# A recurrent attention layer with a routed feed-forward layer: setup order, step waits, weight loading, group sizes and bias products are changed together

## The chip, the cores and the metric

One core of a Trainium2 chip runs the whole kernel in one launch. The metric is the device time in microseconds (us); lower is better.

## The reference

Eight sequences of 1024 tokens with 128 channels pass through two residual layers, both normalised before and after:

```python
x = x + _layernorm(attn(_layernorm(x)))      # 16 heads of 8, recurrent with decay, chunks
x = x + _layernorm(moe(_layernorm(x)))

# attn: xx = previous token - x; r,k,v,g = (x + xx * maa) @ W.T ; g = gelu(g)
#   per chunk: att = rc @ kc ; yc = att * Wmat @ vc + rc @ state * wb
#   yn = group norm over each head of 8 ; out = (yn * ln_w + ln_b) * g @ Wo.T
# moe:  shared = new_gelu(xf @ Wfc_s + bfc_s) @ Wproj_s + bproj_s
#   gate = the two largest of 8 softmax probabilities, divided by their sum
#   routed = sum over experts of (new_gelu(xf @ Wfc[e] + bfc[e]) @ Wproj[e] + bproj[e]) * gate[e]
```

The two gates of a token add up to 1.

## The kernel before

**Tiles.** The 8192 tokens are 16 tiles of 512 (`TOK`), four chunks of 128 each. Every engine runs the same hand-written loop `for z in SLOTS`; a stage of tile t stands at slot `z = 16 t + Z_...`, so one tile starts every 16 slots. The constants `Z_STATS` to `Z_SCAT` are these places, and the order of the `if` blocks inside a slot is the order on the engine. Engines execute in order and meet through semaphores, so an instruction that waits holds back all that follows on its engine.

**Attention part of a tile.** VectorE (DVE) takes the statistics (`a_stats`), GpSimd (POOL) the inverse root (`a_rstd`), DVE the shift (`nmr`), ScalarE (ACT) normalises (`a_xn`, into `xn` and the high half of `xha`), DVE forms the low half (`a_xl`), SyncE (SP) transposes by DMA (`a_xT`, into `xta`), TensorE (PE) projects (`a_prj`, `a_g`), ACT evicts to `rkv` (`a_ev`), POOL scales (`a_kr`, into `kend` and `rpow`) and forms the eight products `kv` (`a_kv`, p = 0 to 7, a ring of 3 buffers), PE applies the decay matrices `toep` (`a_toep`), DVE multiplies and reduces (`a_prod`), adds (`a_y`) and runs the group norm (`g_chain`, `g_yn`).

**Routed part.** After the output product (`b_o`), the residual (`b_x1`) and the second norm, `b_xl` and `b_xT` make the transposed tile `xTt`. `route` and `place` find the two experts and the place of each token, and POOL scatters the tokens into rows in DRAM (`scatter`, 8 indirect DMAs a tile). Tiles form groups, `GROUP = (2, 4, 5, 4, 1)`. When a group is complete, `blocks` makes its table and SP loads sorted blocks (`x_load`, four DMA transposes into `xX`) for units of four blocks of 128 rows. A unit is `fc` (four steps), `gelu` on ACT, `proj`, `evict` on ACT and `y_store` on SP. A shared unit ("S") stands for each tile, a routed one ("X") where `schedule` puts it: unit m begins at slot 4 m, its products follow at 4 m + 4, its eviction is at 4 m + 8 and its store at 4 m + 9. There are 42 routed and 16 shared units; the last 14 (m = 72 to 85) follow the last shared one. Each group gets `XUNITS` units, 6, 10, 12, 10 and 4, since every expert's rows are rounded up to blocks. When the last unit of a group is stored, POOL gathers the two rows of each token (`gather`, 8 indirect DMAs a tile), DVE adds them (`combine`), ACT squares (`f_sq`), POOL takes the root (`f_rs`), DVE writes (`f_out`) and SP stores (`f_store`). `c_acc` is the load of the shared result.

**Bias of the projection.** `bprow` holds the centred biases of the nine experts, in a high and a low half of `wexp`. `proj` adds the bias as a product with rows of ones (`onesr`) ahead of the four products with `hid`:

```python
mm(o, onesr[0:64, :], row, True, False)
for j in range(J):
    i = mm(o, hid[:, n % 2, j, qs(b)], at_w(PR + j * 2 * C), False, j == J - 1)
```

**Setup and weights.** Ahead of the loop stand the loads, constants and decay matrices. The nine experts' weights are prepared inside the loop, expert i at `PREP0 + PREP_STEP * i` = 4 + 6 i: `w_sub` on POOL, then at +1 `w_bias` on SP (the bias row `bfc` as a DMA of its own) and `w_fc_hi` on ACT, which waits for it, at +2 `w_low` on POOL, at +3 `w_proj` on ACT, at +5 the load of expert i + 2. Zero fills of the rows in DRAM (138 of 256 KB) are spread over the slots of SP.

Of the kernel before, what the change touches and what calls it, by code (L numbers as in the profile page):

```python
# [7 lines left out]
I32 = mybir.dt.int32  # L8
# [6 lines left out]
P = 128  # L15
# [27 lines left out]
GROUP = (2, 4, 5, 4, 1)  # L43
# [15 lines left out]
Z_STATS, Z_RSTD, Z_NMR, Z_XN, Z_XL, Z_XT, Z_EDGE, Z_PRJ, Z_G = 0, 1, 2, 3, 4, 5, 7, 8, 12  # L59
Z_KR, Z_RT, Z_KVM, Z_ST, Z_INT, Z_KV, Z_TOEP, Z_RS, Z_Y = 13, 14, 15, 16, 17, 14, 15, 16, 24  # L60
Z_SQ, Z_GN, Z_YN, Z_YNT, Z_ZT, Z_ZZ, Z_O, Z_OSQ, Z_ORS, Z_X1 = 25, 26, 28, 29, 30, 31, 32, 33, 34, 35
Z_XST, Z_XRS, Z_XN2, Z_XL2, Z_XT2, Z_LG, Z_ROUTE, Z_RANK, Z_PLACE = 36, 37, 38, 40, 41, 44, 45, 46, 47
Z_SCAT = 54
PREP0, PREP_STEP = 4, 6
# [87 lines left out]
def build(nc, x, maa_k, maa_v, maa_r, maa_g, decay, faaaa, wr, wk, wv, wg, wo, ln_w, ln_b,  # L152
          wfc_s, bfc_s, wproj_s, bproj_s, w_router, wfc, bfc, wproj, bproj, out):
    ctx = ExitStack()
    with ctx:
# [42 lines left out]
        tbl = [sb(f"tbl{i}", [1, 2 * BLKMAX], I32) for i in range(2)]  # L198
# [6 lines left out]
        kv = [sb(f"kv{i}", [P, TOK]) for i in range(3)]  # L205
# [44 lines left out]
        def one_row(name, n, dt=F32):  # L250
# [86 lines left out]
        def table(g):  # L337
            return tbl[g % 2][0:1, 0:2 * NBLK[g]].rearrange("p (i f k) -> p i f k", f=2, k=BLK)
# [5 lines left out]
        def _(sp):  # L344
# [11 lines left out]
            sp.dma_start(xd[:, 0, Q:2 * Q, :], xv[:, 0, Q:2 * Q, :]).then_inc(s["x_in1"], 16)  # L356
            sp.dma_start(wrt[:, :], w_router).then_inc(s["rest_in"], 16)
# [7 lines left out]

            def w_load(i):

                e = E if i == 0 else i - 1
                if i >= 2:
                    sp.wait_ge(s["w_lo"], i - 1)  # L370
                    sp.wait_ge(s["w_pr"], J * (i - 1))
                sp.dma_start(w_fc[i % 2], wfc[e] if e < E else wfc_s).then_inc(s[f"w_in{i % 2}"], 16)
                src = wfc[e] if e < E else wfc_s
                sp.dma_start(w_last[i % 2][:, :], src[C - 1:C, :].rearrange("a c -> (a c)").partition_broadcast(P))\
                  .then_inc(s[f"w_in{i % 2}"], 16)
                src = wproj[e] if e < E else wproj_s
                sp.dma_start(w_pr[i % 2].rearrange("p (j c) -> p j c", c=C), src.rearrange("(j p) c -> p j c", p=P))\
                  .then_inc(s[f"w_in{i % 2}"], 16)

            def w_bias(i):  # L380
                e = E if i == 0 else i - 1
                sp.wait_ge(s["w_sub"], i + 1)
                sp.dma_start(w_fc[i % 2][P - 1:P, :], bfc[e:e + 1, :] if e < E else bfc_s.rearrange("(a c) -> a c", a=1))\
                  .then_inc(s[f"w_row{i % 2}"], 16)


# [66 lines left out]

            w_load(0)
            w_load(1)
            for b in range(1, B):
                sp.dma_start(xd[:, b, :, :], xv[:, b, :, :]).then_inc(s[f"x_in{b + 1}"], 16)
            for z in SLOTS:
                t = tile_at(z, Z_XT)
# [9 lines left out]
                for i in range(EXP):  # L469
                    if z == PREP0 + PREP_STEP * i + 1:  # L470
                        w_bias(i)
                    if z == PREP0 + PREP_STEP * i + 5 and i + 2 < EXP:
                        w_load(i + 2)
# [13 lines left out]
        def _(pool):  # L487
# [40 lines left out]
            pool.wait_ge(s["rest_in"], 16 * 2)  # L528
            pool.tensor_tensor(wrt[:, :], wrt[:, :], wrtb[:, :], ALU.subtract).then_inc(s["r_sub"], 1)
# [37 lines left out]
            def a_kv(t, p):  # L567
# [3 lines left out]
                past(pool, "a_toep", n - 2)  # L571
                k, v = hq(rkv[:, K_, :], p), hq(rkv[:, V_, :], p)
                pool.tensor_tensor(kv[n % 3][:, :].rearrange("p (f n m) -> p f n m", n=N, m=N),  # L573
# [44 lines left out]

            for z in SLOTS:
                t = tile_at(z, Z_RSTD)  # L620
                if t is not None:
                    a_rstd(t)
# [11 lines left out]
                for p in range(HP):  # L634
                    t = tile_at(z, Z_KV + p)
                    if t is not None:
                        a_kv(t, p)
                for i in range(EXP):
                    if z == PREP0 + PREP_STEP * i:
                        w_sub(i)  # L640
                    if z == PREP0 + PREP_STEP * i + 2:
                        w_low(i)
# [4 lines left out]
                if z == 1:  # L647

                    pool.wait_ge(s["toep_e"], H)
                    pool.affine_select(out=toep[:, :, :], in_=toep[:, :, :], compare_op=ALU.is_ge, fill=0.0,  # L650
                                       base=-1, pattern=[[0, H], [1, P]], channel_multiplier=-1)\
                        .then_inc(s["toep_m"], 1)


        @block.scalar
        def _(act):
# [824 lines left out]
```

## Time and profile before

| what | value |
|---|---|
| three runs | 949.15, 955.59, 959.75 us; median 955.59 |
| the profiled execution | 951.84 us, of which the span on the core is 950.1 us |
| mean granted TensorE clock | 0.928 of full speed |
| busy | PE 760.9, DVE 583.0, POOL 530.2, ACT 426.9 us |

The durations of the profile belong to the execution of 951.84 us, so sums are made against that, and it is 3.75 us (0.4%) under the median. Busy time on PE is a sum of modelled intervals; the weight loads (PEld) overlap it. A row of the timeline gives the start in us from the start of the span, the duration, the engine, the line, the operation with out<-in, and how often it stands there in a row; behind it in brackets stands how long the engine had been idle and who ended that.

### The profile page before, as it was taken

The page shows a single profiled execution, that of the slowest core. Times are in us where ns is not written, and L with a number is a line of the kernel's source. Part 1 is how long each engine was busy: PE and PEld are TensorE (multiplying, and loading weights), DVE is VectorE, ACT ScalarE, POOL GpSimd, SP SyncE. Part 2 cuts the span into 40 slices and gives each one's busy share as a digit, 9 for nine tenths or more (in the row PEclk, how much of TensorE's full clock was granted, in tenths as well). Part 3 has the DMA queues.
Part 4 walks back from the last instruction along what each step waited for, and adds up shares of the span by engine and source line. Part 5 has one row for each costly group of instructions (what it writes and reads, how often), then busy time and mean ns, then how long its engine had stood idle before and what let it go on. Part 6 is the DMA issues. An engine that isn't in the chain of part 4 may idle for free.

```text
span 950.1 us, 20547 instructions
## 1 busy us (share of the span) xinstructions
PE 760.9 (80%) x6068; PEld 598.0 (63%) x6068; DVE 583.0 (61%) x1769; ACT 426.9 (45%) x1053; POOL 530.2 (56%) x594
## 2 busy tenths in 40 slices
PE   1366766778989999898999899899998999988400
PEld 1244443566868767585878677687777888777400
DVE  3388886987778878487977768466874221021132
ACT  3645654444454445455454445445443533433111
POOL 4356564656366465757655455837572744452773
PEclk9898887989999999999999999999999999999765
DMA  6543634336153333615344133515233444354441
GB/s 194 163 133 112 167 130 169 108 102 197 57 159 123 115 104 100 182 46 139 100 125 129 62 94 83 138 34 123 79 102 87 118 112 107 82 134 118 107 113 41
DMA packets 171805, 108.98 MB, mean 115 GB/s; under 512 B 94243, under 2 KB 145579, under 8 KB 171702
## 3 DMA queue, kind: packets, MB, share of 16 engines
q1 hardware_dynamic: 163510, 90.86, 33.6%
q0 software_dynamic: 8192, 16.79, 6.2%
q8 instruction: 58, 0.95, 0.4%
q14 instruction: 45, 0.37, 0.2%
HBM read 24.22 MB, written 63.96 MB: 93 GB/s over the span
## 4 chain that ended last, share of the span: by engine, by line
PE 44%; SPq 16%; DVE 13%; issue 10%; POOL 6%; DMA 5%; ACT 4%; POOLq 0%; ACTq 0%; DVEq 0%
PE bank L1218 43%; SPq L426 9%; POOL yg L614 4%; DMA xTt<-xhl 2%; DVE prod L902 2%; DVE y L912 2%; SPq L440 2%; SPq L405 1%; DMA yg<-in_L_ffn_bfc 1%; SPq L396 1%; SPq L389 1%; DVE asg L1001 1%; DMA rows<-yw 1%; DVE gtm L937 1%; POOL frs L535 1%
## 5 line engine op out<-in xcount | busy, mean ns | idle before, releaser
L1218 PE MATMUL bank<-wexp,hid 128*128 (+1 forms) x1856 | 272.9, 291 | 0.0
L1218 PEld LDWEIGHTS bank<-wexp,hid 128*128 128x128 f32 x1856 | 228.5, 194 | 16.1
L735 ACT ACTIVATE hid<-bank 128x512 f32<-128x512 f32 x232 | 136.3, 595 | 176.1 <-PE bank L1218 163.9
L1218 PE MATMUL bank<-kv,toep 128*128 128x256 f32 x512 | 144.5, 408 | 22.8 <-DVE prod L902 10.3
L614 POOL DMA_INDIRECT yg<-rows,slots x128 | 125.3, 979 | 62.9 <-issue 37.2
L1218 PE MATMUL bank<-xX,wexp 128*128 128x128 f16 x2016 | 146.8, 221 | 14.1 <-ACT hid L735 12.3
L573 POOL TENSOR_TENSOR kv<-rkv 128x512 f32<-128x512 f32 x128 | 136.3, 1080 | 19.3 <-PE bank L1218 19.1
L597 POOL DMA_INDIRECT rows<-xhl,slots x128 | 125.9, 984 | 37.6 <-issue 36.4
L1218 PEld LDWEIGHTS bank<-xX,wexp 128*128 x2016 | 130.4, 99 | 24.1 <-issue 17.4
L1218 PEld LDWEIGHTS bank<-kv,toep 128*128 128x128 f32 x512 | 93.1, 200 | 40.5 <-issue 22.0
L902 DVE TENSOR_TENSOR prod<-bank,rkv 128x512 f32<-128x512 f32 x128 | 87.2, 681 | 20.3 <-PE bank L1218 18.2
L911 DVE TENSOR_REDUCE y<-prod 128x32 f32<-128x256 f32 x128 | 79.1, 618 | 5.4
L1093 DVE SCALAR_TENSOR_TENSOR acc<-yg,gk,acc 128x128 f32<-128x128 f32 x128 | 35.0, 347 | 70.4 <-DMA acc<-shared 45.9
L1218 PE MATMUL bank<-xTt,wexp 128*128 128x512 f16 x192 | 55.9, 402 | 27.3 <-DMA xTt<-xhl 16.9
L912 DVE TENSOR_REDUCE y<-prod 128x32 f32<-128x256 f32 x128 | 77.7, 607 | 0.0
L1218 PE MATMUL bank<-wa_lo,xta 128*128 128x384 f16 x128 | 43.7, 341 | 29.7 <-DMA xta<-xha 20.7
L741 ACT ACTIVATE yw<-bank 128x512 f32<-128x512 f32 x58 | 34.6, 597 | 70.2 <-PE bank L1218 55.5
L1218 PE MATMUL bank<-wa_hi,xta 128*128 128x384 f16 x256 | 65.6, 340 | 0.0
L1218 PE MATMUL bank<-wexp,onesr 64*128 (+1 forms) x232 | 52.8, 228 | 12.2 <-ACT yw L741 8.3
L1218 PEld LDWEIGHTS bank<-wexp,onesr 64*128 64x128 f16 x232 | 21.5, 93 | 62.4 <-issue 53.2
L533 POOL TENSOR_SCALAR ave<-amv 128x4 f32<-128x4 f32 x16 | 3.1, 192 | 94.4 <-DVE amv L861 94.1
L658 ACT ACTIVATE rkv<-bank 128x384 f32<-128x384 f32 x64 | 30.5, 488 | 54.1 <-PE bank L1218 52.4
(183 smaller groups left out, 1061.4 us busy)
## 6 DMA issues: line engine op xcount, KB each, us to landing
rows<-zeros SPq DMA_DIRECT2D x138, 256.0 KB, 2.6
rows<-yw SPq DMA_DIRECT2D x168, 64.0 KB
shared<-yw SPq DMA_DIRECT2D x64, 64.0 KB
acc<-shared SPq DMA_DIRECT2D x16, 256.0 KB, 3.1
out<-ob SPq DMA_DIRECT2D x16, 256.0 KB, 2.5
xres<-in_L_attn_x SPq DMA_DIRECT2D x7, 512.0 KB, 7.2
xX<-rows SPq DMA_TRANSPOSE x168
yg<-in_L_ffn_Wfc SPq DMA_DIRECT2D x8, 256.0 KB, 2.7
```

What stands on the lines that cost most here:

```text
L426: sp.dma_start_transpose(dst[:, b], rows_of[g][bass.ds(v, P), :].bitcast(F16))\
L573: pool.tensor_tensor(kv[n % 3][:, :].rearrange("p (f n m) -> p f n m", n=N, m=N), k.unsqueeze(3).to_broadcast([P, 2 * Q, N, N]), v.unsquee ...
L597: pool.indirect_dma_start(out=rows_of[g].bitcast(F16), out_offset=bass.IndirectOffsetOnAxis(ap=slots[:, 2 * Q * u + i:2 * Q * u + i + 1], ...
L614: pool.indirect_dma_start(out=yg[u % 2][:, P * i:P * (i + 1)], out_offset=None, in_=rows_of[g], in_offset=bass.IndirectOffsetOnAxis(ap=slo ...
L658: return act.activation(o, i, ACT.Copy, scale=scale)
L735: act.activation(hid[:, n % 2, j, :], bkF[j % 2][:, :], ACT.Gelu_apprx_tanh, scale=FC_DESCALE)\
L741: act.activation(yw[n % 2][:, :], bkP[:, :], ACT.Copy, scale=PROJ_DESCALE).then_inc(s["y_ev"], 1)
L902: dve.tensor_tensor(prod[n % 2][:, :].rearrange("p (f n m) -> p f n m", n=N, m=N), bkT[n % 2][:, :].rearrange("p (f n m) -> p f n m", n=N, ...
L911: dve.tensor_reduce(y4[:, 2 * p], p5[:, 0], AX.X, ALU.add)
L912: dve.tensor_reduce(y4[:, 2 * p + 1], p5[:, 1], AX.X, ALU.add).then_inc(s["a_red"], 1)
L1093: dve.scalar_tensor_tensor(out=a, in0=yg[u % 2][:, (Q * k + q) * P:(Q * k + q + 1) * P], scalar=gk[:, 2 * Q * u + Q * k + q:2 * Q * u + Q ...
L1218: return pe.matmul(o, lhsT, rhs, start=start, stop=stop, **k)
```

## The change

Five things are changed together.

1. **Setup.** On ACT the parameter copies go ahead of the decay matrices, V first, and the decays are split around the first tile; the first `a_rstd` and `nmr` go ahead of the loop; the preparation of `bprow`, `wo_t` and the router's weights moves behind the first tile's steps on DVE. The mask of `toep` is done in two halves. The loads of sequences 1 to 7 are issued inside the loop. PE's waits are moved to where the operand is read.
2. **Steps.** `a_stats` and `a_rstd` run 7 and 5 slots earlier, `nmr`, `a_xn`, `a_xl`, `a_xT` and `a_edge` one to two earlier; `b_xl` stands first in slot 41 instead of in slot 40; `blocks` two slots later, `scatter` two earlier. `kv` has 5 buffers instead of 3 and its products stand at 14, 14, 15, 15, 16, 17, 18, 19. There are three tables instead of two.
3. **Weights.** Step 8 instead of 6, from slot 6. The bias row is loaded with the weights, `w_sub` leaves it alone, and `w_proj` comes before `w_fc_hi`.
4. **Groups.** (2, 3, 4, 4, 2, 1); `XUNITS` are 6, 8, 10, 10, 6, 4, which is 44 routed units and 140 fills. The last unit is again m = 85, and 14 routed units again follow the last shared one.
5. **Bias products.** The shared bias is added to each routed one (one new DVE instruction on 64x1024), the shared units have no bias product, and in routed units it stands behind the four others.

```diff
-GROUP = (2, 4, 5, 4, 1)
+GROUP = (2, 3, 4, 4, 2, 1)
-Z_STATS, Z_RSTD, Z_NMR, Z_XN, Z_XL, Z_XT, Z_EDGE, Z_PRJ, Z_G = 0, 1, 2, 3, 4, 5, 7, 8, 12
+Z_STATS, Z_RSTD, Z_NMR, Z_XN, Z_XL, Z_XT, Z_EDGE, Z_PRJ, Z_G = -7, -4, 0, 1, 3, 4, 6, 8, 12
+Z_KV = (14, 14, 15, 15, 16, 17, 18, 19)
+Z_BLOCKS, Z_SCAT = 49, 52
+PREP0, PREP_STEP = 6, 8
...
+        KB = 5
+        kv = [sb(f"kv{i}", [P, TOK]) for i in range(KB)]
...
+                sp.dma_start(w_fc[i % 2][P - 1:P, :], bfc[e:e + 1, :] if e < E else bfc_s.rearrange("(a c) -> a c", a=1))\
+                  .then_inc(s[f"w_in{i % 2}"], 16)
...
+                    if z == 32 * b - 20:
+                        sp.dma_start(xd[:, b, :, :], xv[:, b, :, :]).then_inc(s[f"x_in{b + 1}"], 16)
...
+            for i in (V_, R_, K_, G_):
+                act.wait_ge(s["setup_t"], 5)
+                copy(wst[:, i, :], (bkA, bkB, bkC, bkT0)[i][:, 0:C]).then_inc(s["setup_ev"], 1)
             act.wait_ge(s["set_p"], 3)
...
                 if z == Z_XN:
+                    decays(range(HP // 2))
                     act.wait_ge(s["wmix"], 2)
                     copy(wa_hi[:, :, :, :], wm, W_SCALE).then_inc(s["wa_ev"], 1)
+                    decays(range(HP // 2, H))
...
+                    dve.tensor_tensor(b3[:, 1:EXP], b3[:, 1:EXP], b3[:, 0:1].to_broadcast([64, E, C]), ALU.add)\
...
-                row = wexp[0:64, bass.ds(places[n][b] + BIAS, C)] if routed else wexp[0:64, BIAS:BIAS + C]
-                mm(o, onesr[0:64, :], row, True, False)
                 for j in range(J):
-                    i = mm(o, hid[:, n % 2, j, qs(b)], at_w(PR + j * 2 * C), False, j == J - 1)
+                    i = mm(o, hid[:, n % 2, j, qs(b)], at_w(PR + j * 2 * C), j == 0, not routed and j == J - 1)
+                if routed:
+                    i = mm(o, onesr[0:64, :], wexp[0:64, bass.ds(places[n][b] + BIAS, C)], False, True)
```

VectorE at the start, from the two diagonals that the first instructions write. First before, then now. `hid` holds the raw and mixed weights here, `anm` is the shift of the first tile, `xX` the biases.

```order
5 L1116 TENSOR_REDUCE hid<-hid 128x16
6 L1118 SCALAR_TENSOR_TENSOR hid<-hid 128x128
7 L1123 TENSOR_TENSOR hid<-hid,pcol 128x512
8 L1126 TENSOR_TENSOR hid<-hid 128x512
9 L1130 TENSOR_REDUCE hid<-xX 64x9
10 L1132 SCALAR_TENSOR_TENSOR xX<-hid,xX 64x1152
11 L1135 TENSOR_REDUCE om<-wo_t 128x1
12 L1137 SCALAR_TENSOR_TENSOR wo_t<-om,wo_t 128x128
13 L1140 SCALAR_TENSOR_TENSOR wrt_lo<-wrt,wrt_hi 128x8
14 L865 SCALAR_TENSOR_TENSOR anm<-amv,ars 128x4
15 L871 SCALAR_TENSOR_TENSOR xha<-xn,xha 128x512
16 L1156 SCALAR_TENSOR_TENSOR wa_lo<-hid,wa_hi 128x1024
```

```order
5 L1121 TENSOR_REDUCE hid<-hid 128x16
6 L1123 SCALAR_TENSOR_TENSOR hid<-hid 128x128
7 L870 SCALAR_TENSOR_TENSOR anm<-amv,ars 128x4
8 L1129 TENSOR_TENSOR hid<-hid,pcol 128x512
9 L1132 TENSOR_TENSOR hid<-hid 128x512
10 L876 SCALAR_TENSOR_TENSOR xha<-xn,xha 128x512
11 L1152 SCALAR_TENSOR_TENSOR wa_lo<-hid,wa_hi 128x1024
12 L1156 SCALAR_TENSOR_TENSOR toep<-ident,lwb,toep 128x128 x16
13 L1160 TENSOR_REDUCE hid<-xX 64x9
```

The shift of the first tile stands right behind the centring of V, and five instructions no longer stand ahead of it.

GpSimd in one tile of the middle, before and then now.

```order
225 L559 TENSOR_TENSOR kend<-rkv,wend 128x16x4x8
226 L559 TENSOR_TENSOR rpow<-rkv,wpow 128x16x4x8
227 L573 TENSOR_TENSOR kv<-rkv 128x512 x3
228 L533 TENSOR_SCALAR ave<-amv 128x4
229 L535 TENSOR_TENSOR ars<-ave,neghalf 128x4
230 L573 TENSOR_TENSOR kv<-rkv 128x512
231 L533 TENSOR_SCALAR ove<-oss 128x4
232 L535 TENSOR_TENSOR ors<-ove,neghalf 128x4
233 L573 TENSOR_TENSOR kv<-rkv 128x512 x3
```

```order
191 L528 TENSOR_SCALAR ave<-amv 128x4
192 L530 TENSOR_TENSOR ars<-ave,neghalf 128x4
193 L555 TENSOR_TENSOR kend<-rkv,wend 128x16x4x8
194 L555 TENSOR_TENSOR rpow<-rkv,wpow 128x16x4x8
195 L569 TENSOR_TENSOR kv<-rkv 128x512 x6
196 L528 TENSOR_SCALAR ove<-oss 128x4
197 L530 TENSOR_TENSOR ors<-ove,neghalf 128x4
198 L569 TENSOR_TENSOR kv<-rkv 128x512 x2
```

The root of the next tile's statistics stands ahead of the row of products, which is five long before it can need a buffer that TensorE still reads, and was three long.

GpSimd at the end of the program, before and then now: the gathers of the last tiles and the roots between them.

```order
297 L614 DMA yg<-rows,slots 128x128 x8
298 L533 TENSOR_SCALAR fve<-fss 128x4
299 L535 TENSOR_TENSOR frs<-fve,neghalf 128x4
300 L614 DMA yg<-rows,slots 128x128 x8
301 L533 TENSOR_SCALAR fve<-fss 128x4
302 L535 TENSOR_TENSOR frs<-fve,neghalf 128x4
303 L614 DMA yg<-rows,slots 128x128 x8
304 L533 TENSOR_SCALAR fve<-fss 128x4
305 L535 TENSOR_TENSOR frs<-fve,neghalf 128x4
306 L614 DMA yg<-rows,slots 128x128 x8
307 L533 TENSOR_SCALAR fve<-fss 128x4
308 L535 TENSOR_TENSOR frs<-fve,neghalf 128x4
```

```order
289 L528 TENSOR_SCALAR fve<-fss 128x4
290 L530 TENSOR_TENSOR frs<-fve,neghalf 128x4
291 L528 TENSOR_SCALAR fve<-fss 128x4
292 L530 TENSOR_TENSOR frs<-fve,neghalf 128x4
293 L610 DMA yg<-rows,slots 128x128 x16
294 L528 TENSOR_SCALAR fve<-fss 128x4
295 L530 TENSOR_TENSOR frs<-fve,neghalf 128x4
296 L528 TENSOR_SCALAR fve<-fss 128x4
297 L530 TENSOR_TENSOR frs<-fve,neghalf 128x4
298 L610 DMA yg<-rows,slots 128x128 x8
```

Before, five tiles' gathers (11 to 15) wait for the stores of unit m = 81 or later; now three do, 13 and 14 in one row of 16 and 15 behind the last unit.

## Rows read from the trace of the kernel before

**Rows 1.** The page: busy us of each engine, share of the span, instructions.
```profile
PE 760.9 (80%) x6068; PEld 598.0 (63%) x6068; DVE 583.0 (61%) x1769; ACT 426.9 (45%) x1053; POOL 530.2 (56%) x594
```

**Rows 2.** Busy time of each engine in four stretches; the first row names the columns.
```profile
core 0: us, PE busy (x) PEld busy (x) DVE busy (x) ACT busy (x) POOL busy (x), PEclk, DMA share, GB/s
26.80:215.50 188.70, 126.74 (x672) 86.65 (x673) 150.25 (x394) 97.16 (x276) 103.45 (x106) 0.85 0.43 133
...
373.50:589.10 215.60, 201.44 (x1632) 157.51 (x1631) 163.57 (x503) 108.51 (x240) 127.82 (x140) 0.98 0.39 107
589.10:690.00 100.90, 95.79 (x822) 76.72 (x821) 65.80 (x192) 46.64 (x103) 60.39 (x64) 0.98 0.38 93
740.00:877.00 137.00, 126.33 (x1257) 108.93 (x1255) 27.49 (x118) 52.77 (x134) 65.19 (x71) 0.98 0.42 108
```

**Rows 3.** Timeline of all engines in the first 50 us.
```profile
7.91 1.12 PE L1224 MATMUL bank<-ident,hid 128*128 128x128 f32 x4
...
11.72 4.76 ACT L785 ACTIVATE toep<-hid,lwb 128x128 f32<-128x128 f32 x16
...
17.06 0.29 DVE L1116 TENSOR_REDUCE hid<-hid 128x16 f32<-128x128 f32 x1 [7.72 <-ACT hid L658]
...
24.45 1.65 ACT L664 ACTIVATE xn<-xres,anm,ars 128x128 f32<-128x128 f32 x4 [7.00 <-DVE anm L865]
...
27.50 2.62 SPq L405 DMA_TRANSPOSE xta<-xha  x2
...
31.47 0.48 PE L1218 MATMUL bank<-wa_lo,xta 128*128 128x384 f16 x1 [20.65 <-DMA xta<-xha]
...
44.47 1.05 POOL L559 TENSOR_TENSOR kend<-rkv,wend 128x512 f32<-128x512 f32 x1
```

**Rows 4.** Waits from 31 to 177 us: us in total, times, longest us.
```profile
POOL wexp L548 <- ACT yg L658: 49.6, 8, 13.2
ACT wexp L658 <- DMA yg<-in_L_ffn_bfc: 29.8, 8, 7.8
```

**Rows 5.** Waits from 177 to 740 us.
```profile
POOL ave L533 <- DVE amv L861: 80.9, 11, 10.2
```

**Rows 6.** Timeline of TensorE: one block of a routed unit near the end.
```profile
840.69 0.83 PE L1218 MATMUL bank<-xX,wexp 128*128 128x128 f16 x12
841.45 0.23 PE L1218 MATMUL bank<-wexp,onesr 64*128 x1
841.61 1.16 PE L1218 MATMUL bank<-wexp,hid 128*128 x8
842.61 0.83 PE L1218 MATMUL bank<-xX,wexp 128*128 128x128 f16 x12
```

**Rows 7.** Timeline of all engines from 148.5 us.
```profile
148.78 5.86 DVE L937 TENSOR_TENSOR gtm<-gsq,gve 128x64 f32<-128x64 f32 x1
...
149.43 1.06 POOL L559 TENSOR_TENSOR kend<-rkv,wend 128x512 f32<-128x512 f32 x1
...
151.44 3.10 POOL L573 TENSOR_TENSOR kv<-rkv 128x512 f32<-128x512 f32 x3
...
155.68 0.69 PE L1310 MATMUL bank<-ident,y 128*128 128x128 f32 x2 [6.43 <-DVE y L945]
```

**Rows 8.** Line 1001 alone: ns min/median/max, first and last start.
```profile
L1001 DVE TENSOR_TENSOR asg<-oh x16: 192/193/5821, 114.5 to 753.2; 128x32 f16<-128x32 f32 x16
```

**Rows 9.** Timeline of TensorE near the end, its longest idle stretch there.
```profile
895.33 1.46 PE L1218 MATMUL bank<-xX,wexp 128*128 128x128 f16 x12 [11.09 <-ACT hid L735]
```

**Rows 10.** Timeline of GpSimd: tile 11's first two gathers, tile 15's last.
```profile
877.40 0.95 POOL L614 DMA_INDIRECT yg<-rows,slots  x1 [15.96 <-DMA rows<-yw]
878.65 0.95 POOL L614 DMA_INDIRECT yg<-rows,slots  x1 [0.30 <-issue]
...
934.17 0.97 POOL L614 DMA_INDIRECT yg<-rows,slots  x1 [0.30 <-issue]
```

**Rows 11.** Timeline of SyncE's queue from 905 us.
```profile
910.34 0.39 SPq L451 DMA_DIRECT2D out<-ob  x1
911.73 1.92 SPq L440 DMA_DIRECT2D rows<-yw  x4
...
933.76 9.78 SPq L451 DMA_DIRECT2D out<-ob  x2
```

More of the change, by code:

```diff
@@ L197, in build @@
         gk = sb("gk", [P, TILES * 2 * Q])
-        tbl = [sb(f"tbl{i}", [1, 2 * BLKMAX], I32) for i in range(2)]
+        tbl = [sb(f"tbl{i}", [1, 2 * BLKMAX], I32) for i in range(3)]
         xn = sb("xn", [P, TOK])
@@ L452, in f_store @@
                              ob[u % 2][:, :].rearrange("p (k c) -> p k c", c=C)).then_inc(s[f"out_done{u % 2}"], 16)
[L454 to L457, printed above, removed]
             for z in SLOTS:
+                for b in range(1, B):
+                    if z == 32 * b - 20:
+                        sp.dma_start(xd[:, b, :, :], xv[:, b, :, :]).then_inc(s[f"x_in{b + 1}"], 16)
                 t = tile_at(z, Z_XT)
@@ L468, in _ @@
                     b_xT(u)
[L469 to L472, printed above, removed]
+                if z == Z_XT:
+                    w_load(1)
+                for i in range(EXP - 2):
+                    if z == PREP0 + PREP_STEP * i + 7:
                         w_load(i + 2)
@@ L646, in _ @@
                     gather(u, part)
[L647 to L651, printed above, removed]
+                if z in (2, 3):
+                    half = slice((z - 2) * HP, (z - 1) * HP)
+                    pool.wait_ge(s["toep_e"], half.stop)
+                    pool.affine_select(out=toep[:, half, :], in_=toep[:, half, :], compare_op=ALU.is_ge, fill=0.0,
+                                       base=-1, pattern=[[0, HP], [1, P]], channel_multiplier=-1)\
                         .then_inc(s["toep_m"], 1)
+                if z == 5:
+                    pool.wait_ge(s["rest_in"], 16 * 2)
+                    pool.tensor_tensor(wrt[:, :], wrt[:, :], wrtb[:, :], ALU.subtract).then_inc(s["r_sub"], 1)
         @block.scalar
@@ L783, in _, with decays @@
             act.activation(wend[:, :], lwb[:, 0:H], ACT.Exp, scale=pidx[:, 1:2]).then_inc(s["set_a"], 1)
[L784 to L794 removed]
+            def decays(heads_of):
+                for h in heads_of:
+                    act.activation(toep[:, h, :], ebar, ACT.Exp, scale=lwb[:, h:h + 1]).then_inc(s["toep_e"], 1)
             b_view = wexp[0:64, :].rearrange("p (e f) -> p e f", f=E_STEP)[:, :, BIAS:BIAS + C]
@@ L1120, in _ @@
             dve.wait_ge(s["set_d"], 4)
+            nmr(anm, amv, ars, "a_rs", "a_nmr", 0)
             dve.wait_ge(s["setup_ev"], 5)
@@ L1148, in _ @@
                 t = tile_at(z, Z_NMR)
-                if t is not None:
+                if t:
                     nmr(anm, amv, ars, "a_rs", "a_nmr", t)
@@ L1160, in _ @@
                                              op0=ALU.mult, op1=ALU.subtract).then_inc(s["late_lo"], 1)
-                    dve.wait_ge(s["toep_m"], 1)
-                    for h in range(H):
-                        dve.scalar_tensor_tensor(out=toep[:, h, :], in0=ident[:, :], scalar=lwb[:, H + h:H + h + 1],
-                                                 in1=toep[:, h, :], op0=ALU.mult, op1=ALU.add)\
-                           .then_inc(s["toep_d"], 1)
                 u = tile_at(z, Z_X1)
@@ L1174, in _ @@
                     nmr(xnm, xmv, xrs, "b_xrs", "b_nmr", u)
-                u = tile_at(z, Z_XL2)
-                if u is not None:
-                    b_xl(u)
                 u = tile_at(z, Z_ROUTE)
@@ L1183, in _ @@
                     place(u)
-                    if u in LAST:
-                        blocks(LAST.index(u))
+                u = tile_at(z, Z_BLOCKS)
+                if u in LAST:
+                    blocks(LAST.index(u))
                 t = tile_at(z, Z_KVM)
```

148 lines of the change are left out of this document (76 added, 72 removed).

## The prediction

> **What bounds the kernel now.** I read the page's busy shares first, then busy time by stretch, the waits of each stretch, and the timelines of both ends. TensorE is busy 80% of the span, VectorE 61% [rows 1], but the stretches differ [rows 2]. In the first, five tiles take 188.7 us; VectorE is busy 150.3, TensorE 126.7 at a mean granted clock of 0.85 (its neighbours in the same rows have 0.98), so nobody is full and the in-order queues wait for each other. In the middle TensorE is busy 201.4 of 215.6 us and sets the pace. From 740 to 877 us it is busy 126.3 of 137.0. After 905 us no matmul is left: GpSimd issues gathers until 934.17, and the end comes at 950.1 [rows 10].
>
> **Setup.** The first projection starts at 31.47 us [rows 3]. Its chain: the transposed weights are ready at about 9.0 (four transposes end at 9.03), but ACT copies them only after the sixteen decays of 11.72 to 16.48; VectorE starts on them at 17.06, and five instructions for biases and router stand ahead of the first tile's shift, so ACT normalises at 24.45; the transposes start at 27.50 and land 4.0 us later. Now: the copies run at 9.1 to 10.0, the shift follows the centring of V at about 11, ACT finishes its small setup work at about 11.8 and normalises (1.65 + 0.6 for the high half) until 14.1, the low half adds 0.7, and 14.9 + 4.0 gives 18.9. The low half of the weights is a second condition, at about 17.6. So the first projection is at about 19, 12.5 us earlier. The next landmark is `kend`, at 44.47 before. It waited for ACT's `w_fc_hi` of experts 0 and 1, which waited for the bias row's own DMA. Now projections of 6.5 us from 19, with ACT's work between, give about 27: 17.5 us earlier. VectorE's moved work (decays 4.3 us, the bias steps about 4, the new instruction on 64x1024 about 1.2 by its neighbours of 64x1152, which take 1.35) stands before the first `a_kvm`, and ends at about 28, just in time. If that cover fails, those instructions cost up to 6 us again. I take **-17**, bounds -11 and -19.
>
> **Weights and step waits in the first five tiles.** ACT waited 29.8 us for the bias rows, and GpSimd 49.6 us for ACT behind it, eight times each [rows 4]; everything behind those instructions waited too. With the bias row loaded with the weights and `w_low` three slots later, both waits should go. How much of it is in the pace? At most 188.7 less VectorE's 150.3 is 38 us, somewhat more where VectorE was itself held up [rows 7]; at least nothing, since ACT and GpSimd then meet the next lateness in the ring (the router chain, `g_chain`). I take **-6**, bounds +4 and -22; I stay near zero because 30 of a tile's 38 us remain VectorE's, and most of the rest stands in chains through several engines.
>
> **The middle.** GpSimd waited 80.9 us in 11 tiles for the next tile's statistics [rows 5], with `kv` queued behind. Moving the statistics ends that, but TensorE is idle for only 14.2 us in the five tiles of 373.5 to 589.1 [rows 2], 2.8 a tile, most of it one-microsecond waits for the gelu, which stay. `blocks` two slots later makes `a_toep` wait longer for it, in six tiles instead of five. I take **-3** for the middle, bounds +8 and -15.
>
> **Two more routed units.** A tile has about 327 PE instructions where it holds two routed units and 411 where it holds three [rows 2]: 215.6 / 5 = 43.1 and 100.9 / 2 = 50.5 us, so a unit costs 7.3 us. Its own work is four blocks of 842.61 - 840.69 = 1.92, 7.7 us [rows 6]; in the last stretch a unit takes 137.0 / 15 = 9.1. Both units fall into the part with tiles (28 before, 30 now; 14 remain behind). **+15**, bounds +13 and +18.
>
> **Bias products.** In rows 6 the bias starts 0.16 us ahead of the products that it precedes, which is what a removed one gives back; 16 shared units lose 4 each, 64 x 0.155 = **-10**. The ends are 64 x 0.23 (its full duration) = -15, and 0 where the tile is not at TensorE's pace. Behind the four others in a routed unit, the same product costs the same; the change of operand type beside it could cost 0.05 us either way on 176 blocks, 9 us: I keep that in the range and take 0, since its cover is the same weight load ahead.
>
> **The end.** Tile 11's first gather starts at G = 877.40, when the last unit of group 3 has been stored; from there 40 gathers, 1.25 us apart (878.65 - 877.40), and the roots between them reach 934.17; 15.9 us later the kernel ends [rows 10]. Now 16 gathers for tiles 13 and 14 follow G, which stands at the same slot (334) and behind the same queue. The 16th starts at G + 18.8. From a tile's last gather to the issue of its output takes 943.5 - 934.2 = 9.4 us [rows 10, 11], so SP stores tile 14 at G + 28. The last unit's store stands behind that, as 911.73 behind 910.34 [rows 11]: 1.9 us of issue and some 3 to land, G + 33. Eight gathers bring the last one to G + 42, and the end to G + 58, where it was G + 72.7. **-15**, bounds -8 and -18. The 11.1 us in which TensorE stood while ACT waited in `f_sq` of tile 11 for the gathers [rows 9] stay: tile 13 has its `f_sq` at the same slot, 341. A second such place is new: group 3 now ends at m = 75, and tile 9 gathers at once (slot 310) with `f_sq` at 317. There 7 slots are 16 us at 9.1 us a unit, and the path (store late by some 6, gathers 10, landing and sum 5) 21: ACT stands for 2 to 8 us, part of which SP uses to catch up. **+3**, bounds 0 and +11.
>
> **Sum.** -17 - 6 - 3 + 15 - 10 - 15 + 3 = -33 against the profiled execution of 951.8, which gives 919; that one is 3.75 us under the median of 955.6, so I expect a median of 922.
>
> **Rival A, slower: longer rows of products on GpSimd.** At 148.78 an instruction of VectorE on 128x64 took 5.86, until GpSimd had finished five products in a row (149.43 to 154.54), and TensorE then waited 6.43 [rows 7]. Line 1001 had one of 5.82, where its median is 0.19 [rows 8]; four such stand in the trace, in 16 tiles. The row is now seven, 7.3 us, and two of its members come earlier, under the router chain. The price is up to 7.3 us a hit. With 4 hits it adds 4 x 2.1 us, half of which my bounds for the middle hold. From about (33 + 4 x 5.9) / 7.3 = 8 hits on the change gains nothing, and with 14 it is 14 x 7.3 - 23 = +79: 1001 us. For it speaks that the products are closer together; against it that VectorE's own products come from PSUM at these slots and were not stretched, and that the hits had to fall in the right place. Chance 0.05.
>
> The Trainium skill, "SBUF — State Buffer", section "Who interferes with whom", says that a VectorE instruction with two SBUF inputs and a GpSimd one that reads SBUF exclude each other, the second blocking until the first has finished. By that a hit would end after one product of 1.05 us and longer rows would cost nothing; rows 7 show the wait lasting through all five.
>
> **Rival B: the start is given back.** The first five tiles are bound by VectorE's chains, so that only the 12.5 us of the first projection remain, the weights' waits give 0, and tile 9's wait costs 8: 922 + 4.5 + 6 + 5 = 938, up to 946 with a second lateness from `blocks`. For it speaks VectorE's 150 of 188.7 us. Chance 0.20.
>
> **Rival C: more than the sum.** GpSimd never late also shortens the first five tiles to VectorE's work without stalls, 150.3 - 5.9 + some 15 us of chains, 159, which is 24 below the 183 that I took, with 3 of that lost again: 901. For it speak the 49.6 and 80.9 us of rows 4 and 5. Chance 0.17.
>
> That the change doesn't do what it says has no room: the order is written out, and nothing reorders it. The forecast (912 to 934) has 0.58. The range of 8 in 10 is 899 to 944. A difference of 1%, 9.6 us, is about what a measurement of this kernel can tell from none: under 946 faster, chance 0.90; between, 0.06; over 965, 0.04.
>
> **What would show it.** The first projection near 19 us and `kend` near 27; no wait of `w_fc_hi` for a bias row and none of `ave` for `amv`; 176 bias products instead of 232; tile pitches with the same units as before; after the last matmul about 30 us instead of 45; and VectorE instructions of 7 us if rival A is at work. I am wrong if the first pitches stay at 38 us and over, if a unit costs 9 us in the middle too, or if ACT stands at tile 9 for 10 us and TensorE with it.

## The result, and the profile after

The changed kernel takes 1003.19 us (median of 4 runs, 999.99 to 1006.14), the kernel before 956.39 beside it (949.15 to 959.75). The ratio is 1.050, with a 95% interval of 1.043 to 1.057. I had forecast 922, and faster with a chance of 0.90. The change costs 47 us, and the prediction is wrong in sign.

The page of the changed kernel, the row that answers to [rows 1] (busy us, share of the span of 1004.3, instructions):

```profile
PE 770.5 (77%) x6172; PEld 623.4 (62%) x6172; DVE 612.6 (61%) x1782; ACT 431.5 (43%) x1063; POOL 538.0 (54%) x595
```

No engine has 54 us more work than before. TensorE has 10 more, in a span that is 54 longer, so it stands still for longer. The stretches of [rows 2] show where: the first row below runs over the first five tiles, the second over the five of 405 to 645, the third over one tile.

```profile
14.00:223.57 209.57, 129.49 (x638) 85.80 (x639) 160.64 (x393) 100.53 (x293) 109.53 (x111) 0.80 0.50 123
405.17:644.66 239.49, 203.02 (x1697) 169.21 (x1696) 174.70 (x514) 112.00 (x253) 140.84 (x152) 0.94 0.38 107
644.66:702.19 57.53, 49.46 (x408) 41.80 (x407) 43.31 (x118) 25.02 (x58) 32.40 (x35) 0.88 0.30 84
```

The first five tiles take 209.57 us instead of 188.7, which is more than the 12.8 us by which the first now starts earlier (14.00 for 26.80). In the second row TensorE has only two us more to do than in the same row of before, and the tiles take 24 us longer; its granted clock is 0.94, where it was 0.98. The tile of the third row took 50.9 us before. So the time went in the first and middle parts, both of which I had forecast as gains. The waits of TensorE name what it waited for (in total, times, longest):

```profile
PE bank L1230 <- DMA xTt<-xhl: 65.9, 9, 12.0
PE bank L1230 <- ACT hid L736: 28.2, 16, 7.7
PE bank L1230 <- DVE tbl L1085: 23.5, 4, 7.0
PE bank L1230 <- DMA xta<-xha: 16.0, 2, 12.4
```

The same view of before has these. The prediction used single ones of them, the 20.7 us at the first projection [rows 3] and the 11.1 us near the end [rows 9], had the fourth only inside the bounds of the middle, and did not have the third:

```profile
PE bank L1218 <- ACT hid L735: 26.2, 12, 11.1
PE bank L1218 <- DMA xta<-xha: 20.7, 1, 20.7
PE bank L1218 <- DMA xTt<-xhl: 16.9, 7, 3.5
...
PE bank L1218 <- DVE tbl L1080: 7.7, 3, 2.9
```

Two waits grew by far the most: for the transposed tile of the router, `xTt`, by 49 us, and for `blocks`' table by 16. For the first, here is one instance through three engines. VectorE finishes the low half of `xhl`:

```profile
188.37 0.68 DVE L978 SCALAR_TENSOR_TENSOR xhl<-xn,xhl 128x512 f16<-128x512 f32 x1
```

SyncE's queue from 186 us on:

```profile
191.14 10.82 SPq L424 DMA_TRANSPOSE xX<-rows  x8
202.08 1.24 SPq L411 DMA_TRANSPOSE xTt<-xhl  x1
```

TensorE's timeline from 194 us, its first instruction there:

```profile
205.29 1.01 PE L1230 MATMUL bank<-xTt,wexp 128*128 128x512 f16 x2 [12.01 <-DMA xTt<-xhl]
```

`xhl` is complete at 189.05, and its transpose is issued at 202.08. Ahead of it stand eight transposes of `xX<-rows`: the loads of a group's first two routed units, four transposes each, which wait for the group's last scattered rows and then take 10.8 us to issue. TensorE loses 12. This is tile 2. The same stands at tiles 5, 9, 13 and 15 (10.50, 10.36, 9.71 and 6.67 us), the first tile behind each group; at tile 15 only one unit's four transposes (6.06 us) stand in that slot.

The cause is in the table of slots. `x_load` of a group's first two units stands at 16 x LAST + Z_SCAT + 5. With `Z_SCAT` 54 that is slot 75 for the first group; with 52 it is slot 73, and 73 is 16 x 2 + 41, the slot of tile 2's `b_xT`. In SyncE's code `x_load` and `y_store` stand ahead of `b_xT` within a slot. So the two slots gained for the scatter put the critical transposes behind a wait and eight transposes of no urgency.

### The profile page after: what moved, and what is told of

Same layout as the page of the kernel before. It is cut to its first block, busy times and chain, and to the rows that moved or that the text cites. A ratio compares the mean times of both kernels' runs of the same rounds, so it can differ in the third digit from the quotient of the medians.

```text
span 1004.3 us, 20952 instructions
## 1 busy us (share of the span) xinstructions
PE 770.5 (77%) x6172; PEld 623.4 (62%) x6172; DVE 612.6 (61%) x1782; ACT 431.5 (43%) x1063; POOL 538.0 (54%) x595
## 4 chain that ended last, share of the span: by engine, by line
PE 40%; SPq 17%; DVE 16%; issue 10%; POOL 8%; DMA 7%; ACT 2%; POOLq 0%; DVEq 0%; ACTq 0%
PE bank L1230 39%; SPq L424 7%; DMA xTt<-xhl 4%; POOL yg L610 4%; POOL rows L593 2%; SPq L368 2%; DVE prod L907 2%; SPq L387 2%; DVE ob L1106 2%; SPq L438 2%; DVE y L917 1%; SPq L403 1%; DVE prp L1031 1%; DMA rows<-xhl,slots 1%; DVE dl L995 1%
## 5 line engine op out<-in xcount | busy, mean ns | idle before, releaser
L1230 PEld LDWEIGHTS bank<-wexp,hid 128*128 128x128 f32 x1920 | 251.8, 199 | 15.8 <-issue 6.7
L736 ACT ACTIVATE hid<-bank 128x512 f32<-128x512 f32 x240 | 141.0, 595 | 209.5 <-PE bank L1230 202.4
L1230 PE MATMUL bank<-kv,toep 128*128 128x256 f32 x512 | 148.5, 419 | 45.4 <-DVE tbl L1085 23.5
L1230 PE MATMUL bank<-xX,wexp 128*128 128x128 f16 x2112 | 155.1, 223 | 16.8 <-ACT hid L736 14.4
L593 POOL DMA_INDIRECT rows<-xhl,slots x128 | 130.7, 1021 | 35.8 <-issue 34.9
L1230 PE MATMUL bank<-xTt,wexp 128*128 128x512 f16 x192 | 59.7, 425 | 79.2 <-DMA xTt<-xhl 65.9
L1230 PEld LDWEIGHTS bank<-xTt,wexp 128*128 128x128 f16 x192 | 14.6, 101 | 95.3 <-issue 67.5
L1230 PE MATMUL bank<-wa_hi,xta 128*128 128x384 f16 x256 | 71.5, 366 | 0.0
L989 DVE MAX8 top<-bank 128x8 f32<-128x8 f32 x64 | 6.3, 161 | 106.5 <-PE bank L1230 106.5
L1106 DVE SCALAR_TENSOR_TENSOR ob<-acc,frs,xres 128x128 f32<-128x128 f32 x64 | 28.6, 509 | 68.5 <-POOL frs L530 68.5
```

The costliest lines, as they stand in the source:

```text
L593: pool.indirect_dma_start(out=rows_of[g].bitcast(F16), out_offset=bass.IndirectOffsetOnAxis(ap=slots[:, 2 * Q * u + i:2 * Q * u + i + 1], ...
L736: act.activation(hid[:, n % 2, j, :], bkF[j % 2][:, :], ACT.Gelu_apprx_tanh, scale=FC_DESCALE)\
L1106: dve.scalar_tensor_tensor(out=ob[u % 2][:, qs(q)], in0=acc[u % 2][:, qs(q)], scalar=frs[:, q:q + 1], in1=chunk_of(xres, u, q), op0=ALU.mu ...
L1230: return pe.matmul(o, lhsT, rhs, start=start, stop=stop, **k)
```

## The experiments

Each was timed in 3 rounds beside the kernel before. That kernel took 953.08 to 953.38 us beside them and 956.39 beside the changed kernel, so a difference taken from 1003.19 may read up to 3 us too large. The repairs below are edits of the changed kernel (written -) into mine (+).

**1. The transposes first.**

```
+                u = tile_at(z, Z_XT2)
+                if u is not None:
+                    b_xT(u)
                 for k in LOAD_AT.get(z, ()):
                     x_load(k)
                 for n in STORE_AT.get(z, ()):
                     y_store(n)
-                u = tile_at(z, Z_XT2)
-                if u is not None:
-                    b_xT(u)
```

> The changed kernel with one edit: in each slot of SyncE's loop the transpose of the second norm (b_xT) stands ahead of x_load instead of behind it; no slot is changed. Theory Q (a queue place): moving the scatter from slot 54 to 52 also moved the first two loads of each group to slots 73, 121, 185, 249 and 281, which are the slots of b_xT of tiles 2, 5, 9, 13 and 15, and there they stand ahead of it, with a wait for the last scatter and eight transposes. TensorE waited 12.0, 10.5, 10.4, 9.7 and 6.7 us for xTt at those five tiles, 49 us, so the time falls by 35 to 50 us, to 953 to 968, and the sum of TensorE's waits for xTt falls from 65.9 to under 25. Rival P (the longer rows of GpSimd products that hold VectorE): no more than 5 us change. Rival W (slow weight loads in the first 150 us): no more than 12 us.

Measured: 946.36 us, ratio to before 0.994 (0.991 to 0.997). The transpose ahead of its neighbours gives 57 us back, 7 more than the most that I had expected. The wait for `xTt` is at 16.1 us, about what it was before the change (16.9):

```profile
PE bank L1230 <- ACT hid L736: 32.2, 15, 9.8
PE bank L1230 <- DVE tbl L1085: 23.6, 4, 7.0
PE bank L1230 <- DMA xTt<-xhl: 16.1, 4, 6.3
```

The waits that went are 50 us. TensorE's same 6172 instructions are busy for 759.2 us instead of 770.5, at a mean clock of 0.914 for 0.89, and that fits the rest. The edit also takes `b_xT` out from behind `y_store`, where it stood before the change too (at 235.5 us TensorE waited 3.55 there for `xTt`), so a part of the 57 us may be that; run 3 is free of it.

**2. `blocks` back at its slot.** `Z_BLOCKS` 49 to 47, all else as changed.

> The changed kernel with Z_BLOCKS 47 instead of 49 and nothing else. If the 23.5 us in which TensorE waited for the table (7.7 before) come from VectorE's place for blocks, behind a product and its two sums, the time falls by 8 to 16 us. Theory Q says no more than that, since the waits for xTt stay. If VectorE only waits elsewhere instead, nothing changes (within 4 us).

Measured: 990.86, ratio 1.041 (1.034 to 1.049), 12 us less than the changed kernel; the wait for the table fell from 23.5 to 10.2. In the changed kernel VectorE has `state`, `prod` and two reductions ahead of it, at 159.3 to 162.3, and `a_toep`, TensorE's first product behind the table, starts 7.00 us late:

```profile
164.84 0.77 PE L1230 MATMUL bank<-kv,toep 128*128 128x256 f32 x1 [7.00 <-DVE tbl L1085]
```

**3. The converse: only `Z_SCAT` 52 in the kernel before.**

> The kernel before with Z_SCAT 52 instead of 54 and nothing else: the scatters and all that hangs on them move two slots forward, the first loads of its five groups to slots 73, 137, 217, 281 and 297; of these 73, 137 and 217 and 281 are slots in which b_xT of a tile stands (16 u + 41). Theory Q: 30 to 45 us slower than before, with waits of about 10 us for xTt at those tiles. Rivals P and W: no slower than 5 us, since neither the products nor the weights are touched.

Measured: 994.89, ratio 1.045 (1.038 to 1.052), and TensorE waits 59.7 us for `xTt`. This one number, changed alone in the kernel before, costs 42 us, and the wait for `xTt` is 43 us longer than the 16.9 of before. The number also moves the scatters and fills by two slots and the gathers of tiles 6, 8, 9 and 10 by 7 to 12, all to earlier places, while every unit keeps its place; the wait alone is as large as the loss. With the first run it shows the cause from both sides.

**4. The weight load of 127 rows as 112 and 15.**

```
-                sp.dma_start(w_fc[i % 2][0:P - 1, :], src[0:P - 1, :]).then_inc(...)
+                for a, b in ((0, 112), (112, P - 1)):
+                    sp.dma_start(w_fc[i % 2][a:b, :], src[a:b, :]).then_inc(...)
```

> The changed kernel, with the load of the 127 weight rows of an expert split in two, of 112 and 15 rows; semaphore counts follow. Theory W: the load of 127 rows runs on one DMA engine, and the next issue on SyncE's queue took 3.7 to 7.8 us instead of 0.43, nine times in the first 150 us, about 40 us of that queue, behind which transposes and fills stand. Then the issues fall to under 1 us, the first projection comes about 3 us earlier, and the time falls by 10 to 25 us. If the queue had slack there, less than 5 us. Theory Q alone says that the waits at tiles 2, 5, 9, 13 and 15 stay at about 10 us each.

Measured: 995.17, ratio 1.045 (1.038 to 1.053), 8 us less, just under the 10 to 25 that I had expected. The first projection starts at 18.62 instead of 23.18. The changed kernel's SyncE queue, one line of the code alone (ns min/median/max, first and last start), shows why:

```profile
L368 SPq DMA_DIRECT2D acc<-in_L_ffn_Wfc x8: 3686/4864/7775, 21.0 to 144.5; - x8
L368 SPq DMA_DIRECT2D acc<-in_L_ffn_Wfc_s x1: 3834/3834/3834, 7.2 to 7.2; - x1
```

L368 is the broadcast of one row to all partitions. It stands right behind the load of 127 rows, and it holds the queue for 3.7 to 7.8 us; with the load split, none of these issues takes over 0.6. In the kernel before, the same broadcast behind a load of 128 rows took this:

```profile
L374 SPq DMA_DIRECT2D acc<-in_L_ffn_Wfc x8: 429/433/454, 10.9 to 112.3; - x8
```

**5. The three repairs together.**

> The changed kernel with three repairs: the transposes of `b_xT` stand ahead of `x_load` within an SP slot, `blocks` goes back to slot 47, and the 127-row load is split into 112 and 15 rows. Theory Q (the three causes are separate and each stands on the path): 946.4 (b_xT first) minus 12 (blocks at 47, as in the second run) minus 8 (112 and 15 rows, as in the fourth) gives 926, with 922 to 932 as its range. Rival: the three overlap, since the tiles wait for one thing or another anyway, and the time stays at 938 to 946. Rival: the groups' seams cost more once the waits are gone, above 946.

Measured: 921.30 (919.09 to 926.3), ratio 0.968 (0.963 to 0.972). The three gains nearly add up: 57 + 12 + 8 = 77 of 82 us, and the time is just under the 922 to 932 that I had expected. That is also the time that I had forecast for the change itself, but not by its own steps, as the next section shows. The page's row:

```profile
PE 755.1 (82%) x6172; PEld 618.2 (67%) x6172; DVE 625.8 (68%) x1782; ACT 430.8 (47%) x1063; POOL 535.0 (58%) x595
```

TensorE runs the same 6172 instructions as in the changed kernel in 755.1 us instead of 770.5, at a mean clock of 0.924 for 0.89. So up to 15 of the 82 us are work done at the lower clock. Where the clock fell can be seen at the wait of tile 2, in the last section: there a wait of TensorE costs more than its own length.

**6. The groups of before in the repaired kernel.** `GROUP` is (2, 4, 5, 4, 1).

> The three repairs with the groups of before, 2, 4, 5, 4 and 1 tiles, in the place of 2, 3, 4, 4, 2 and 1: two routed units fewer, five tiles' scatter and gather seams at other places. By the prediction's own terms the new groups cost +15 (two units of 7.3 us), save 15 at the end and cost 3 at tile 9, so the old groups should give the time of the repaired kernel, within -3 to +3. If the units cost more than 7.3 us each (rival), the old groups are faster by over 5; if the shorter end is worth more than forecast, they are slower by over 5.

Measured: 923.91, ratio 0.971 (0.966 to 0.977), 2.6 more than run 5, and the intervals overlap. The new groups as a whole are worth nothing that can be measured, as the sum of the terms +15, -15 and +3 had said; the run tests that sum and none of the three.

**7. The kv part undone in the repaired kernel.** The change gave GpSimd's products `kv` five buffers instead of three and two slots fewer.

```
-Z_KV = (14, 14, 15, 15, 16, 17, 18, 19)
+Z_KV = (14, 15, 16, 17, 18, 19, 20, 21)
-        KB = 5
+        KB = 3
```

> The three repairs, with the buffers of kv cut from 4 to 3 and its products in slots 14 to 21. The theory that GpSimd's product rows hold VectorE (the prediction's rival A) expects their places to matter: a change of 5 us or more either way. The queue theory expects less than 3 us either way, since PE's waits for xTt and blocks were the cost.

Measured: 903.77 (902.78 to 910.83), ratio 0.950 (0.945 to 0.955), 17.5 us less than run 5. The queue theory, which I held, allowed under 3, so rival A is at work after all. (Buffers go from five to three here; the 4 in the expectation is a slip.) The same place, tile 9's products, first in run 5 (GpSimd, then VectorE):

```profile
389.58 1.05 POOL L556 TENSOR_TENSOR kend<-rkv,wend 128x512 f32<-128x512 f32 x1
390.59 1.05 POOL L556 TENSOR_TENSOR rpow<-rkv,wpow 128x512 f32<-128x512 f32 x1
391.59 6.19 POOL L570 TENSOR_TENSOR kv<-rkv 128x512 f32<-128x512 f32 x6
```

```profile
389.06 7.72 DVE L1023 TENSOR_SCALAR gk<-th 128x4 f32<-128x4 f32 x1
396.70 1.11 DVE L1024 TENSOR_SCALAR gk<-th 128x4 f32<-128x4 f32 x1
397.72 0.17 DVE L1026 SCALAR_TENSOR_TENSOR pos<-iota,bank 128x32 f32<-128x32 f32 x1
```

and in run 7:

```profile
385.09 1.06 POOL L556 TENSOR_TENSOR kend<-rkv,wend 128x512 f32<-128x512 f32 x1
386.09 1.05 POOL L556 TENSOR_TENSOR rpow<-rkv,wpow 128x512 f32<-128x512 f32 x1
387.10 3.11 POOL L570 TENSOR_TENSOR kv<-rkv 128x512 f32<-128x512 f32 x3
391.10 1.07 POOL L570 TENSOR_TENSOR kv<-rkv 128x512 f32<-128x512 f32 x1 [0.89 <-PE bank L1231]
```

```profile
384.56 5.68 DVE L1023 TENSOR_SCALAR gk<-th 128x4 f32<-128x4 f32 x1
390.15 0.16 DVE L1024 TENSOR_SCALAR gk<-th 128x4 f32<-128x4 f32 x1
```

VectorE's instruction on 128x4 stands while GpSimd's row of products runs. With five buffers the row is eight long: the first instruction stands through seven of them and the next through the eighth, and VectorE is free at 397.7. With three it is five long, since the next product has to wait for TensorE, and VectorE is free at 390.2. Stretched by over 2 us are 5 instructions with 28.9 us in run 5, 4 with 20.7 in run 7. VectorE's whole busy time falls from 625.8 to 605.2, so smaller stretches, of one product or so, make up the rest.

**8 and 9. Which half of the kv part.** Run 8 has five buffers with the slots of before, run 9 three buffers with the slots of the change.

> The repaired kernel (921.3) with its five kv buffers kept and the products spread over slots 14 to 21, as before the change. If the places make GpSimd's rows of products collide with VectorE (slots theory), this one gives most of the 17.5 back that the run with both edits gained: about 904 to 908. If it is the ring (with five buffers GpSimd runs five products in a row without waiting for TensorE, and VectorE stands through the row), this one stays at 918 to 922.

> The repaired kernel (921.3) with three kv buffers and the products kept in slots 14 to 19 as the change has them. Ring theory: GpSimd waits for TensorE after three products, VectorE gets in between, and the time is about 904 to 908. Slots theory: 918 or more, perhaps slower still, since seven products are due in six slots and two of them wait for a buffer with everything behind them.

Measured: 907.95 (904.53 to 910.40), ratio 0.951 (0.944 to 0.958), and 907.39 (907.15 to 908.40), ratio 0.952 (0.945 to 0.959). Neither theory holds alone: either edit taken back gives some 13.5 of the 17.5 us. The long rows need both, earlier products and buffers to put them in: the rows of tiles 4 to 15 are of seven or eight in run 5, of six in run 8 and of five in runs 9 and 7. That fits a loss that begins mostly above six in a row, but places and buffers change with the length. How the 17.5 us divide between holds of VectorE and what they make late, these runs do not show.

**10. The kv part undone in the changed kernel itself.**

> The changed kernel (1003.2) with only its kv part undone: three buffers, slots 14 to 21. If the kv part costs the same wherever it stands, this gives 1003 - 17 = 986. If the waits of TensorE for the transposed tiles cover it (the tiles are late by more than GpSimd's rows cost), it stays at 998 to 1003, and the 17 us only show once those waits are gone.

Measured: 996.84 (996.28 to 998.00), ratio 1.046 (1.038 to 1.053), 6 us instead of 17. TensorE's wait for `xTt` grows from 65.9 to 82.2 us in this run: while TensorE waits there, most of what VectorE loses is covered. This is why the trace of the changed kernel did not accuse it.

**11. The bias part alone in the kernel before.**

> The kernel before with the bias part of the change alone: the shared expert's output bias is folded in, the bias products stand behind the others or are dropped. The prediction's term is 64 products of 0.155 us off TensorE's path, -10: 943 against 953. The rival is that PE waits at those places anyway, and the time stays within 2 us of the kernel before.

Measured: 947.85 (8 runs, 944.12 to 951.23), ratio 0.994 (0.991 to 0.997): 5.5 us, about half of my term.

**12. Run 7 with the sums and norms of gathered tiles two slots later.**

```
-        spots = (tail, tail + 6, tail + 7, tail + 8, tail + 9)
+        spots = (tail, tail + 8, tail + 9, tail + 10, tail + 11)
```

> The repaired kernel with the kv part undone (903.8) and the four steps of summing and normalising the gathered rows two slots later (8, 9, 10 and 11 slots behind a tile's first gather instead of 6 to 9). ACT's f_sq stands less and with it TensorE: it waited 9.8 and 7.5 us in the tail of tiles 9 and 13 for it. Expected -3 to -8, 896 to 901. The rival is that the end of the last tile moves out by as much as the middle gains, since the same steps stand behind the last gathers: then within 2 us of 903.8.

Measured: 899.74 (899.01 to 900.12), ratio 0.944 (0.937 to 0.950), the fastest of all, 4 us less than run 7. The gathers of tiles 10, 11, 12 and 14 follow by one to three slots. The gain is small because the wait changes its place. TensorE in run 7, behind the gathers of tiles 9 and 13:

```profile
797.06 1.46 PE L1231 MATMUL bank<-xX,wexp 128*128 128x128 f16 x12 [11.16 <-ACT hid L737]
...
859.63 1.46 PE L1231 MATMUL bank<-xX,wexp 128*128 128x128 f16 x12 [6.05 <-ACT hid L737]
```

and in run 12:

```profile
801.87 2.07 PE L1231 MATMUL bank<-wexp,hid 128*128 x8 [9.52 <-ACT yw L743]
...
861.90 2.07 PE L1231 MATMUL bank<-wexp,hid 128*128 x8 [9.59 <-ACT yw L743]
```

ACT still stands for the gathered rows, only at another of its instructions.

## Why the prediction was wrong, point by point

**The step that failed** is in "The middle" and the sum: I wrote nothing at all of what `Z_SCAT` 52 does to SyncE's queue. I had followed SyncE's queue at the end of the program, and for the tiles of the middle I had looked at the other engines only. What is queued ahead of a transpose that TensorE waits for could be read from the slot tables with no trace, and [rows 11] show that the order in that queue is kept. Before the change a row of eight such transposes took 11.52 us of SyncE's queue, at 193.41; four such rows and one of half the length are +52, and the forecast would have been on the right side. In its place the runs showed 57 us (run 1) and 42 us (run 3).

Since this wait covers other effects, I compare the steps with runs 5 and 7, which have 5 to 7 us of it in all, by the starts of `xha`'s low half in tiles 1, 4 and 15: 58.96, 177.01 and 640.03 before; 44.48, 157.82 and 634.24 in run 5; 44.52, 154.28 and 619.54 in run 7.

**Setup, -17.** In the changed kernel the first projection started at 23.18, where I had 19, and `kend` at 31.48, where I had 27. The 127-row load cost the 4.5 us of the first; with it repaired the projection starts at 18.7, my figure, but `kend` at 31.6 still: 12.9 us earlier than before and not 17.5. The rest is a second wait. The prediction had the moved setup work of VectorE set against the first `a_kvm` alone, and not against GpSimd. `kend`'s operand `rkv` is complete at 26.2 in run 5, about as I had it, but the change puts the root of tile 1's statistics ahead of `kend` on GpSimd, and VectorE takes these statistics only behind the moved setup work, until 30.2. GpSimd in run 5:

```profile
30.34 0.19 POOL L529 TENSOR_SCALAR ave<-amv 128x4 f32<-128x4 f32 x1 [4.61 <-DVE amv L867]
30.61 1.02 POOL L531 TENSOR_TENSOR ars<-ave,neghalf 128x4 f32<-128x4 f32 x1
31.60 1.05 POOL L556 TENSOR_TENSOR kend<-rkv,wend 128x512 f32<-128x512 f32 x1
```

No run moves it back. At tile 1 run 5 is 14.5 us ahead. The term should have been -14. I had costed the change of 128 rows to 127 at nothing.

**Weights and step waits, -6.** From tile 1 to tile 4 run 5 gains another 4.7, run 7 another 8.3. The waits of ACT for bias rows went, as said: the changed kernel has none. The size of the term was right for the kernel without its collisions.

**The middle, -3, bounds +8 and -15.** I had `blocks` as a later wait of `a_toep` and let the bounds of this term hold it; it alone costs 12 (run 2). From tile 4 to tile 15 run 7 takes 465.3 us with 1092 products of `xX` where before took 463.0 with 960, that is 2.75 units more (48 products each). At 7.3 a unit less 0.155 for each of some 43 shared bias products, no other gain would give 463.0 + 20.1 - 6.7 = 476.4. Run 7 is 11 under that, run 5 (476.4) just on it. So by this estimate the middle was worth -11 without the kv part and 0 with it. In the changed kernel the same stretch takes 528.9 us, 52 over the 476.4.

**Two more units, +15, and the end, -15, and tile 9, +3.** Run 6 finds their sum at -2.6, within the error of its runs, where I had +3. The end itself is as forecast: in the changed kernel tile 13's first gather is this, of GpSimd's timeline:

```profile
947.34 1.07 POOL L610 DMA_INDIRECT yg<-rows,slots  x1 [12.09 <-DMA rows<-yw]
```

The span ends at 1004.3, G + 57.0, where I had G + 58 and [rows 10] give G + 72.7. The wait behind tile 9 was forecast as 2 to 8 us of ACT's: TensorE stands 7.69 in the changed kernel and 11.16 in run 7. That of tile 13 is 6 us, where tile 11 had 11.09 before and I had let it stay. In run 7 the two together are 6 us more than before, where I had +3, bounds 0 and +11; the 11 us at tile 9 alone I had named as a sign of being wrong.

**Bias, -10.** Measured at -5.5 alone (run 11), between its bounds. Taking 64 products of 0.155 us off TensorE is only a gain where TensorE sets the pace; in the first tiles and behind gathers it doesn't. That is my reading, no run divides it.

**Rival A** had 0.05 and a condition, that hits fall in the right place. It costs 17.5 us in run 7 against run 5, 6 in the changed kernel. I had priced it by rows of seven; rows of seven and eight stand in the trace. The mechanism and size per hit were right (7.72 us at 389.06), the chance was far too low, and I counted only hits of full length. Its price for 14 hits, 1001 us, lies next to the measured 1003 by accident: the changed kernel has 5 instructions stretched by over 2 us, 28.0 us in all, where before had 4 with 22.7. The Trainium skill, "SBUF — State Buffer", section "Who interferes with whom", would have the hold end after one instruction of GpSimd; the 7.72 us over seven of them speak against it again.

**Rival B** didn't come about as I had it: tile 5 starts at 223.57 in the changed kernel, 8 us later than before, and at 196.69 in run 5. So the start was given back, and more, by the three collisions and not by VectorE's own pace. **Rival C**, 901, is the number that the change gives without its three collisions and its kv part, 903.77, but not by C's mechanism: that had the first five tiles at 159 us, and they take 177.1 in run 7. The forecast of 922 met run 5 because two errors cancelled. Run 7 ends 49 us before the kernel before, by their spans of 901.0 and 950.1, where my sum was -33: 8 of the 16 are the middle, and most of the rest lies behind tile 15, where no run divides it. The kv part, which I had at nearly nothing, costs those 16 again. It is no evidence that the sum was sound.

## What to carry to other kernels

Where a table of slots sets the order, list every step that lands in the same slot on the same queue before and after, and ask of each whether it waits: a step moved two slots earlier cost 42 us alone, through a neighbour that it never touched, and that neighbour put first gave 57 back. More buffers do not only take waits away: they let an engine run a longer row in one go, and an instruction of VectorE can stand through the whole row, 7.72 us here. When a large wait is found, test what it covers as well, since the kv part showed 6 us in front of it and 17.5 behind it.

## What the runs showed of the hardware

A load of 127 rows of the weights, instead of 128, makes the next issue on SyncE's queue take 3.7 to 7.8 us, against 0.43 to 0.45 behind 128 rows and under 0.6 when the 127 are given as 112 and 15. The whole cost is 8 us here. The Trainium skill, "DMA: Bandwidth & Descriptors", section "Why a DMA increments its semaphore by 16 and not by 1", says that a transfer of 127 partitions is given to one engine of sixteen, where 128 go to all; by its rule, the largest divisor up to 16, 112 would too. That agrees with the run in direction; that the queue itself is held behind such a load, the rows show and the page does not say.

TensorE's mean granted clock was 0.89 in the changed kernel and 0.924 with the same instructions and fewer waits, a difference of 15.4 us of busy time. Around the wait of tile 2 in the changed kernel (193.3 to 205.3) the rows show the clock fall while TensorE stands, to half of full speed, which is its lower level of 1.2 GHz, and its work behind the wait run at that:

```profile
193.00:199.00 6.00, 0.28 (x2) 0.00 (x0) 5.62 (x9) 1.77 (x2) 5.92 (x7) 0.76 0.20 45
199.00:205.20 6.20, 0.00 (x0) 0.00 (x0) 0.00 (x0) 0.00 (x0) 2.88 (x3) 0.50 0.48 119
205.20:209.00 3.80, 3.71 (x9) 1.35 (x10) 0.00 (x0) 0.00 (x0) 0.00 (x0) 0.50 0.92 255
213.00:223.00 10.00, 10.00 (x97) 9.27 (x96) 8.73 (x20) 6.27 (x20) 3.63 (x4) 1.00 0.20 66
```

The first three products of `xTt` behind it take 0.59 to 0.64 us each, where the median of all 192 products with that operand is 0.38. In the first five tiles the mean clock was 0.80, with TensorE busy for 129 of 210 us, where run 7 has 0.88:

```profile
14.10:191.20 177.10, 120.80 (x638) 82.61 (x639) 158.02 (x392) 100.28 (x294) 107.92 (x109) 0.88 0.47 139
```
